# First batch's feed-forward product: four row tiles by seven half products per pair, and the next batch's preparation beside the other four

**Profile.** How to read it: one execution, slowest core, us unless ns; L and a number is a source line. 1 busy time by engine, 2 the same in 40 slices (tenths; PEclk the granted TensorE clock), 3 DMA queues, 4 the chain that set the end, 5 groups by cost and what they waited for, 6 DMA issues and landing times.

```text
span 691.4 us, 8828 instructions
## 1 busy us (share of the span) xinstructions
PE 668.9 (97%) x3210; PEld 309.7 (45%) x3210; DVE 429.3 (62%) x700; ACT 251.5 (36%) x279; POOL 109.7 (16%) x214
## 2 busy tenths in 40 slices
PE   3779999999999999999999999999999999999997
PEld 3534444444444444444444444444444444444443
DVE  4886257597345755566233449968988898665122
ACT  5664445016352443442202247619562221111000
POOL 1361000010000111001000100002032545213121
PEclk9989999999999999999999999999999999999999
DMA  8999937016392976856931547000365794745203
GB/s 306 401 318 260 319 105 268 1 32 137 85 289 45 237 150 156 235 132 149 205 117 44 153 152 241 5 0 2 62 121 103 114 237 87 203 81 130 83 1 121
DMA packets 144406, 101.71 MB, mean 147 GB/s; under 512 B 121584, under 2 KB 121584, under 8 KB 140400
## 3 DMA queue, kind: packets, MB, share of 16 engines
q1 hardware_dynamic: 144224, 101.21, 54.6%
q10 hardware_dynamic: 144, 0.00, 0.0%
HBM read 54.53 MB, written 16.78 MB: 103 GB/s over the span
## 4 chain that ended last, share of the span: by engine, by line
PE 93%; DMA 4%; SPq 1%; ACT 0%; DVE 0%; issue 0%; ACTq 0%; DVEq 0%
PE Y L847 32%; PE Y L820 31%; PE corr L904 14%; PE Y L904 14%; DMA KW<-in_ctx 2%; DMA stage<-in_ctx 2%; PE corr L836 2%; SPq L336 1%; ACT XT L656 0%; ACT XT L617 0%; DVE A1T L1175 0%; PE corr L865 0%; SPq L326 0%; DVE X L1373 0%; PE corr L932 0%
## 5 line engine op out<-in xcount | busy, mean ns | idle before, releaser
L820 PE MATMUL Y<-A,A1T 128*128 128x512 bf16 x1024 | 225.6, 382 | 1.5 <-DVE A1T L1175 1.5
L847 PE MATMUL Y<-KW,XT 128*128 128x512 fp8e4 x1024 | 221.7, 379 | 0.0
L820 PEld LDWEIGHTS Y<-A,A1T 128*128 128x128 bf16 x1024 | 100.8, 99 | 124.2 <-issue 5.7
L847 PEld LDWEIGHTS Y<-KW,XT 128*128 128x128 f16 x1024 | 99.0, 98 | 119.0
L989 DVE BATCH_NORM_STATS2 bn<-X 128x6 f32<-128x512 f32 (+1 forms) x128 | 78.9, 679 | 1.7 <-issue 1.6
L1124 DVE SCALAR_TENSOR_TENSOR X<-Y,par,X 128x512 f32<-128x512 f32 (+1 forms) x32 | 24.0, 751 | 77.6 <-PE Y L847 77.6
L667 ACT ACTIVATE a<-uq,par 128x512 bf16<-128x512 uint8 x32 | 23.1, 721 | 128.3 <-DVE uq L1025 120.8
L1117 DVE SCALAR_TENSOR_TENSOR X<-Y,par,X 128x512 f32<-128x512 f32 x64 | 47.3, 747 | 33.0 <-PE Y L820 33.0
L569 POOL TENSOR_TENSOR X<-X,A 128x512 f32<-128x512 f32 x32 | 48.1, 1521 | 99.9 <-DVE A L1379 57.2
L617 ACT ACTIVATE cq<-stage,par 128x1024 uint8<-128x1024 f32 x44 | 52.3, 1227 | 23.7 <-DVE A L1059 17.0
L684 ACT ACTIVATE hl<-X,w 128x512 f16<-128x512 f32 (+5 forms) x40 | 27.9, 719 | 67.3 <-POOL w L532 35.0
(11 more groups left out here) (109 smaller groups left out, 611.6 us busy)
## 6 DMA issues: line engine op xcount, KB each, us to landing
stage<-in_ctx SPq DMA_DIRECT2D x48, 512.0 KB, 6.2
X<-in_x SPq DMA_DIRECT2D x16, 1024.0 KB, 7.3
out<-X SPq DMA_DIRECT2D x15, 1024.0 KB, 5.0
KW<-in_ctx SPq DMA_DIRECT2D x16, 512.0 KB, 9.4
KW<-in_L_ffn_kernel SPq DMA_DIRECT2D x2, 2048.0 KB, 10.5
XT<-hl SPq DMA_TRANSPOSE x37, 3.4
A1T<-a SPq DMA_TRANSPOSE x32, 3.9
out<-X SPq DMA_DIRECT2D x1, 512.0 KB, 2.6
```

The lines of the kernel that those rows point to most:

```text
L820: last = nc.tensor.matmul(Y[y % 4][:, :], A1T[:, t, m, :], A2[:, C % 2, t, :], start=(t == 0), stop=(t == KT - 1))
L847: last = nc.tensor.matmul(Y[q % 4][:, :], XT[:, p, t // UK, h, t % UK, :], KW[:, t, q * W:(q + 1) * W], start=(t == 0 and h == 0), stop=(t ...
```

**Starting point.**

- time, median of 3: 692.73 us (692.0 to 693.15)
- the profiled execution: its time, its span: 693.13 us, 691.4 us
- TensorE (PE) busy: 668.9 us, 97%
- VectorE (DVE) busy: 429.3 us, 62%
- ScalarE (ACT) busy: 251.5 us, 36%
- GpSimd (POOL) busy: 109.7 us, 16%
- chain that ended last: PE 93%, DMA 4%, the queue's sequencer 1%
- matmuls of L847 (second product, first batch): x1024, 221.7 us busy, 0.0 idle before
- matmuls of L820 (first product, both batches): x1024, 225.6 us busy, 1.5 idle before
- matmuls of L932 (one column, beside the loop): x16, 2.7 us busy

**Task.**

```
for each of 2 batches, x is 1024 x 2048, ctx is 2048 x 2048, kernel is 2048 x 2048 of zeros and ones
x = x + tanh(g_xattn) * ( fake_quant(layernorm(x)) @ fake_quant(ctx) )       # 0..255, rounded
x = x + tanh(g_ffn) * scale * ( ei(layernorm(x)) @ kernel )                  # ei: last 20% of columns times -4
out = x
```

**Patch.** The first batch's tiles 0 to 3 become two pairs that go through `product_s` as the second batch's four pairs do (`EARLY = 2`); tiles 4 to 7 keep `product2`. The looped slots are written out, and the one-column matmul in them is gone. The weight sums are made for the first batch too, into other places, with T4 in three packing steps instead of two since the first batch's weights must stay as they are. The temporaries U share one place (`u_temp[:, j]`), so a pair's first copy waits for the last addition of the pair before. The next batch's stores, x loads, normalization and 16 context granules move beside the two pairs' end and tiles 4 to 7.

```diff
+    EARLY = 2
+    ALL = EARLY + PAIRS
+    PLAIN = 2 * EARLY
...
+        LN1_AT = {4: [((8, 0), (8, 1)), ((8, 2), (8, 3)), ((9, 0), (9, 1)), ((9, 2), (9, 3))],
+                  5: [((10, 0), (10, 1)), ((10, 2), (10, 3)), ((11, 0), (11, 1)), ((11, 2), (11, 3))],
+                  6: [((12, q),) for q in range(NC)], 7: [((13, q),) for q in range(NC)]}
...
 @block.tensor
                 if b == 0:
-                    slots(nc.tensor, slot)
-            for i in range(PAIRS):
+                    for i in range(EARLY):
+                        for k in range(NOP):
+                            for j in range(2):
+                                product_s(i, k, j)
+                    for m in range(PLAIN, MT):
+                        for q in range(NC):
+                            product2(m, q)
+                            if m == 6 and q == 0:
+                                column_sums(NC)
+            for i in range(EARLY, ALL):
...
-                        if not isinstance(m, int):
-                            nc.tensor.matmul(corr[:, NC - 1, 0:1], ones[:, :], ones[:, 0:1], start=True, stop=True)
...
 @block.vector
+            def pack_t(i, step):
...
+                if step == 0:
+                    ins = ts(w["T1"], B22, TB * 257.0, None, ALU.add)
+                elif step == 1:
+                    ins = tt(w["T3"], w["T1"], B12, ALU.subtract)
+                elif step == 2:
+                    ins = tt(w["T2"], w["T3"], B11, ALU.add)
+                elif step == 3:
+                    ins = ts(w["T1"], B22, 2 * TB * 257.0, None, ALU.add)
+                elif step == 4:
+                    ins = tt(w["T1"], w["T1"], w["T2"], ALU.subtract)
+                elif step == 5:
+                    ins = ts(w["T4"], B21, 2 * TB * 257.0, None, ALU.add)
+                elif step == 6:
+                    ins = tt(w["T4"], w["T4"], w["T2"] if i else B11, ALU.subtract)
+                else:
+                    ins = tt(w["T4"], w["T4"], w["T3"], ALU.subtract)
...
+            def first_pair_early(m):
+                if m == 0:
+                    pack_t(0, 3)
+                    pack_t(0, 4)
+                if 1 <= m <= 2:
+                    stats2(0, m - 1)
+                if m == 3:
+                    normalize(0, 0)
+                if m == 4:
+                    operand_lo(0)
+                if m == 5:
+                    operand_lo(1)
+                if m == 6:
+                    normalize(0, 1)
...
+            def lead_pair(i, pack_rest, next_stats):
...
+                take_11(i)
+                pack_rest()
+                stats2(b, T + 2)
+                carry_2(i)
+                stats2(b, T + 3)
+                normalize(i + 1, 0)
+                operand_lo(n + 7)
...
+            def slot0(m):
                 for q in range(NC):
+                    if q == 2 and m < MT - 2:
+                        stats2(0, m + 2)
+                    if m < MT - 1 and q < NC - 1:
+                        lo(m + 1, q + 1)
+                    elif m < MT - 2:
+                        lo(m + 2, 0)
+                    if q:
+                        take2(m, q - 1)
...
+                    if m < 6:
+                        summed(g)
...
+                    for L, c in LN1_AT[m][q]:
+                        u_round(L, c, L % 2, L - MT)
...
+                    if (m, q) in STATS1_AT:
+                        stats1(L, L - MT, L % 2)
```

More of the change, by code:

```diff
@@ L295, in after_add, with phase, in_phase, tile_of @@
             return i * ADDS + ADDED[name][j]
+        def phase(i):
+            return 0 if i < EARLY else 1
+        def in_phase(i):
+            return i - EARLY * phase(i)
+        def tile_of(i, r):
+            return 2 * in_phase(i) + r
+        def leads(i):
+            return in_phase(i) == 0
         def bank_of(i, k, j):
-            return BANKS[((i * NOP + k) * 2 + j) % 8]
+            return BANKS[((in_phase(i) * NOP + k) * 2 + j) % 8]
         def ready(i, k, j):
             return (i * NOP + k) * 2 + j + 1
-        def source(k):
+        def source(n):
+            i, k = divmod(n, NOP)
+            norm = norms[phase(i)]
             return {"A11": norm[:, 0], "A12": norm[:, 1], "A22": norm[:, 3], "S1": s_temp[:, 0],
                     "S2": s_temp[:, 1], "S3": norm[:, 0], "S4": norm[:, 1]}[OPERANDS[k]]
[L310 to L319, removed]
+        def slot_of(n):
+            return (n - EARLY * NOP * phase(n // NOP)) % SLOTS
+        def hl_of(n):
+            return (n - EARLY * NOP * phase(n // NOP)) % HLS
+        def hl_turns(n):
+            return 16 * sum(hl_of(i) == hl_of(n) for i in range(n + 1))
+        def wait_for_user(eng, b, T):
+            if b == 0 and T >= PLAIN + 2 or b == 1 and T < 2:
+                done = NC * (T - 2 - PLAIN + 1 + b * MT)
+                eng.wait_ge(hi_ready, done)
+                eng.wait_ge(lo_ready, done)
+            elif T >= 2:
+                i = T // 2 - 1 + b * EARLY
+                eng.wait_ge(s_src, src_of(i, "A22" if T % 2 else "A12"))
         @block.sync
@@ L355, in turn_a1, with turn_hl @@
                     .then_inc(a1_turned[q % 2], 16)
[L357 to L363, removed]
+            def turn_hl(T, q):
+                if q == 0 and T >= PLAIN + 2:
+                    sp.wait_ge(y_ready, g2(0, T - 2, NC - 1) + 1)
+                elif q == 0:
+                    sp.wait_ge(s_ready, ready(1, 2 if T == PLAIN else 0, 1))
+                sp.wait_ge(lo_ready, (T - PLAIN) * NC + q + 1)
+                sp.dma_start_transpose(XT[:, T % 2, q].rearrange("p h t c -> p (h t) c"),
                                        hl[:, q % 2].rearrange("p h n -> p (h n)"))\
@@ L379, in _, with store_out @@
             load_kw(1)
[L380 to L388, removed]
+            def store_out(m):
+                sp.wait_ge(y_taken, g2(0, m, NC - 1) + 1)
+                sp.dma_start(out_t[0, m], X[:, m, :]).then_inc(out_stored[m % 2], 16)
             def stored(b, m, p):
@@ L426, in _, with turn_operand @@
-            for m in range(MT):
-                slot0(m, m)
-            store_out(0, MT - 1, 1)
+            def turn_operand(n):
+                i = n // NOP
+                own = n - EARLY * NOP * phase(i)
+                if own >= SLOTS:
+                    sp.wait_ge(s_ready, 2 * (n - SLOTS) + 2)
+                elif own < 2:
+                    if phase(i):
+                        sp.wait_ge(t_ready, 20)
+                elif own < 6:
+                    sp.wait_ge(y_ready, a2_users_done(NC * phase(i) + NC - 1))
+                else:
+                    sp.wait_ge(t_ready, 16 * (phase(i) + 1))
+                sp.wait_ge(s_lo, n + 1)
+                sp.dma_start_transpose(ring[slot_of(n)].rearrange("p (t c) -> p t c", c=P),
+                                       hls[hl_of(n)].rearrange("p h n -> p (h n)")).then_inc(s_turned[hl_of(n)], 16)
@@ new lines, in store_half @@
+            def store_half(i, r, cols, done, by=s_taken):
+                m = tile_of(i, r)
+                sp.wait_ge(by, done)
+                sp.dma_start(out_t[phase(i), m, :, cols], X[:, m, cols]).then_inc(out_stored[r], 16)
+            whole = slice(0, D)
+            for k in range(NOP):
+                turn_operand(k)
+            for k in range(NOP):
+                turn_operand(NOP + k)
+            store_half(0, 0, whole, after_take(0, "X12", 1))
+            store_half(0, 1, whole, after_take(0, "X21", 1))
@@ new lines, in _ @@
+            load_next(0, 0)
+            load_next(1, 1)
+            turn_hl(PLAIN, 0)
+            turn_hl(PLAIN, 1)
+            sp.wait_ge(s_ready, ready(1, 2, 1))
+            load_ctx(32)
+            load_ctx(33)
+            turn_hl(PLAIN, 2)
+            sp.wait_ge(s_ready, ready(1, 3, 1))
+            load_ctx(34)
+            load_ctx(35)
+            turn_hl(PLAIN, 3)
+            store_half(1, 0, whole, after_take(1, "X12", 1))
+            turn_hl(PLAIN + 1, 0)
+            def slot0(m):
+                for q in range(NC):
+                    if m < MT - 1 and q < NC - 1:
+                        turn_hl(m + 1, q + 1)
+                    elif m < MT - 2:
+                        turn_hl(m + 2, 0)
+                    load_ctx(36 + NC * (m - PLAIN) + q)
+                    if m == PLAIN:
+                        if q == 0:
+                            store_half(1, 1, whole, after_take(1, "X21", 1))
+                        if q in (1, 2):
+                            load_next(q + 1, q - 1)
+                    elif q == 0:
+                        store_out(m - 1)
+                    elif q == 1:
+                        load_next(m - 1, (m - 1) % 2)
+                    for L, c in LN1_AT[m][q]:
+                        turn_a1(L, L - MT, c)
@@ L489, in _, with stepped, rstd1 @@
             gt = nc.gpsimd.tensor_tensor
-            def rstd1(L, p, n):
+            steps = [0]
+            def stepped(ins):
+                steps[0] += 1
```

(347 more changed lines are left out.)

464 lines of the change are left out of this document (119 added, 345 removed).

**Outcome.** Run time went up by 6.7%.

| | before | after |
|---|---|---|
| time, median | 692.63 us | 738.67 us (737.93 to 739.17) |
| ratio after / before | | 1.0665, interval 1.0649 to 1.0681 |
| span of the profiled execution | 691.4 us | 736.6 us |
| TensorE busy | 668.9 us, 97% | 662.4 us, 90% |

The change made the kernel 46.0 us slower. A gain of 13.7 us was forecast.

What follows compares the result with a forecast made beforehand. TensorE was taken to bound the changed stretch: 692.7 us less 14.3 us (13.9 from half products, 0.4 from one-column matmuls) gives 678.4 us. With 0.6 us allowed for short waits, the forecast was 679.0 us, range 677.8 to 683.5.

Steps and rivals of the forecast that it cites:

- TensorE bounds the stretch: First batch's feed-forward product: TensorE runs without a gap, 32 matmuls per 6.93 us, so its time sets the pace.
- the gain of 14.3 us: First batch's two pairs: half products save 13.9 us, dropping sixteen one-column matmuls 0.4 us more, all on the path setting the end.
- VectorE's 5.8 us of extra packing: Beside the first batch's first pair: three T4 packing steps bring VectorE to about 47 of 48.5 us; operands have slack.
- only 0.6 us of waits: Allowance for short waits in the last four tiles or at the first pair's start.
- about 38 of 55 us: Last four tiles of the first batch: VectorE's estimated busy time, up from 34.58 of 55 us.
- near full beside tiles 4 and 5: VectorE has stretches near full there, where two chunks of the next batch's normalization run per group.
- the strongest way to the slower side: Last four tiles: VectorE, ScalarE, transpose DMA round trips exceed 6.93 us; 16 groups of 8 us cost 17 us; slower 0.04.
- the 678.4 us of the prediction's sum: Whole kernel: 692.7 us less the 14.3 us saved on TensorE, before the 0.6 us allowed for short waits.

**Why the prediction was wrong, and by what.**

**The main cause.** In the last four tiles of the first batch the DMA queue issued the load of each context granule (0.5 MB) in the very group of 32 matmuls in which ScalarE scales it, a distance of zero, behind the transpose of the next operand. Before, the loads ran four groups ahead or more. ScalarE waited 98.2 us for 12 granules, everything of the next group stood behind it in program order, and a round took 12.4 us in the mean where TensorE takes 6.93. With the loads issued three groups ahead and nothing else changed the kernel took 688.6 instead of 738.7 us; one group ahead was as good, 687.1 us. The other way round, the kernel before with only its loads brought to distance zero went from 692.3 to 734.8 us (a single run). Both directions give the size, 50 and 43 us. Whether a load in the same group, but ahead of the transpose, would have been early enough was not run.

**That TensorE bounds the stretch, and the gain of 14.3 us is on its path: right.** The two pairs took 96.7 us where four tiles in the old way take 110.8, with no gap between their matmuls.

**That VectorE's 5.8 us of extra packing beside the first pair would be absorbed: right.** The three steps took 1.22, 2.29 and 2.29 us. VectorE was busy 43.06 of 48.5 us there (about 47 was estimated), and TensorE never waited in either pair.

**That the last four tiles would need only 0.6 us of waits: this is the step that failed.** The prediction counted VectorE's work, about 38 of 55 us, and found room. The count was fair: with loads and statistics moved, VectorE is busy 67.91 of 114 us there, less than the forecast share. Nor was it near full beside tiles 4 and 5, as expected: it was busy 27.6 of the 44 us from 256 to 300 us. What the prediction did not count is the order in which the transfers are issued. The new kernel has `load_ctx` of granule g and `scale` of granule g in the same group, both with index 36 + 4(m - 4) + q, and the trace before had the transfer's latency, 4.2 to 6.2 us from issue to landing, and no wait of ScalarE for it. The two together say that 4 us or more enter each round.

**That the strongest way to the slower side was round trips over 6.93 us per group: the right mechanism, mis-sized and given too little chance.** It was named with 8 us per group over 16 groups and 695.5 us, at a chance of 0.04 for slower. The loads were issued 12.4 us apart in the mean (twelve of them from 259.25 to 396.20 us), and the last four tiles took 53.2 us more than TensorE's 110.8. Of that, 45.2 us are idle time and 7.5 us a clock at its lower level after the gaps. The next product took another 7.3 us more (119.1 instead of 111.8), and they are gone as well once the loads are three groups ahead (111.8). The engines' strict order carries this: by the Trainium skill, "PSUM — Partial Sum Buffer", section "Engine vs sequencer instructions", the queues of ScalarE and VectorE are strict FIFO. The trace agrees: ScalarE's `hi` of the next group (the first f16 part of a normalized tile), 0.80 us of work that needs nothing of the context, stood behind the granule's scaling in ten of the twelve rounds, and in the last two there was no such work left; VectorE waited up to 8.5 us for it.

**A second wait hid behind the first.** With the loads three groups ahead, 8.7 us of TensorE's idle time were left; VectorE stood at the next batch's statistics for an x tile whose load had just been issued. With the loads three groups ahead and the statistics of two x tiles taken two groups later, the kernel took 681.0 us, 11.2 us (1.55%) faster than before, against 679.0 predicted for the whole change. Alone, with the loads still in their own group, the same move gave nothing (738.4 us). So of the 60 us between the 678.4 us of the prediction's sum and the 738.7 measured, the loads' place is 50.1, the statistics' place 7.6, and 2.6 are left. That it was the x tiles' arrival is inferred from where VectorE stood and from this move; the 2.5 us of idle that remain were not traced further.

**What to carry to other kernels.**

When work is squeezed beside fewer groups, count for each transfer how many groups lie between its issue and its first use, before and after the change; an engine's busy share says nothing on it. A distance of zero puts the whole latency into the round trip, and in kernels whose engines run in program order unrelated work waits too. One group of distance was enough here. After such a wait is mended, look for the next one that it hid, and test it on the mended kernel.

**What the runs showed of the hardware.**

The slow stretch was not short of bandwidth. There the DMA engines were 52% busy (139 GB/s), and a 0.5 MB load landed in 4.8 us in the median (3.9 to 10.0). With loads and statistics moved they were 85% busy (212 GB/s), a load landed in 5.1 us (4.1 to 6.7), and TensorE idled 2.5 us in all. After each of the gaps of 6.0, 22.2 and 16.6 us TensorE started again at 1.2 GHz, which made 7.5 us over the stretch in the kernel after. Where the one gap left was 2.5 us, the same matmuls took 0.1 us more (111.0 busy against 110.9).
